# Fewer chains for the last scatter-adds of a mixture-of-experts decoder layer, and one chain read whole

## The edit

Scatters 0 to 24 keep their chains (p mod 3). Scatters 25, 26 and 27 go to the chains that `LAST_CLOSED[(p + 1) % 2]` gives. Chain 1, which ends with scatter 22, is read in four loads of 512 KB, each of two tiles; two are issued as soon as scatter 22 has landed, two after GpSimd has issued its last scatter. VectorE joins its halves in two operations 1024 wide, so that TensorE has three products per tile everywhere. VectorE adds the halves of tiles 0 to 3 ahead of the first row statistics, and those of tiles 4 to 7 between them.

```diff
@@ -58,8 +58,10 @@
 CHAINS = 3
 SUMMED = 4
 SCATTERED = PAIRS - SUMMED
-FIRST_CLOSED = SCATTERED % CHAINS
-LAST_CLOSED = tuple(c for c in range(CHAINS) if c != FIRST_CLOSED)
+FIRST_CLOSED = 1
+LAST_CLOSED = (0, 2)
+TWO_CHAINS = SCATTERED - 3
+CHAIN = [p % CHAINS for p in range(TWO_CHAINS)] + [LAST_CLOSED[(p + 1) % 2] for p in range(SCATTERED - TWO_CHAINS)]
 HALF = NTOK // P // 2
 MARK_FROM = SCATTERED - 5
 NEG = -1.0e30
@@ -257,7 +259,15 @@
         def early_sums(q):
 
             weights_in, count = loaded(MID_FROM + q * LATE_GRP)
-            return weights_in, count + 16
+            return weights_in, count + 32
+
+        def scattered(p):
+
+            return S["scat"][CHAIN[p]], 16 * CHAIN[:p + 1].count(CHAIN[p])
+
+        def closed(c):
+
+            return S["scat"][c], 16 * CHAIN.count(c)
 
         ACCS = 2 * CHAINS
         keys_of_all = con[:, 0:NTOK // 2].bitcast(F16)
@@ -513,24 +523,25 @@
             sp.wait_ge(S["wd_mm"], RING + LATE)
             sp.wait_ge(S["gu"][0], fin_base[0])
             def load_sums(t, c):
-                at = 4 if c == FIRST_CLOSED else 2 * LAST_CLOSED.index(c)
+                at = 2 * LAST_CLOSED.index(c)
                 sp.dma_start(fin[:, t, at:at + 2, :],
                              acc_d[c].rearrange("(r h) d -> r h d", h=2)[t * P:(t + 1) * P]).then_inc(S["gu"][t], 16)
 
-            sp.wait_ge(S["scat"][FIRST_CLOSED], 16 * len(range(FIRST_CLOSED, SCATTERED, CHAINS)))
+            def load_closed(q):
+                for t in range(q * HALF, (q + 1) * HALF, 2):
+                    sp.dma_start(fin[:, t:t + 2, 4:6, :].rearrange("p t h d -> p t (h d)"),
+                                 acc_d[FIRST_CLOSED][t * 2 * P:(t + 2) * 2 * P].rearrange("(t p h) d -> p t (h d)", p=P, h=2)
+                                 ).then_inc(early_sums(q)[0], 16)
+
+            sp.wait_ge(*closed(FIRST_CLOSED))
+            load_closed(0)
             sp.wait_ge(S["zeroed"], 2)
-            for q in range((TILES - HALF) // 2):
-                t = HALF + 2 * q
-                sp.dma_start(fin[:, t:t + 2, 4:6, :].rearrange("p t h d -> p t (h d)"),
-                             acc_d[FIRST_CLOSED][t * 2 * P:(t + 2) * 2 * P].rearrange("(t p h) d -> p t (h d)", p=P, h=2)
-                             ).then_inc(early_sums(q)[0], 16)
+            load_closed(1)
             for c in LAST_CLOSED:
-                sp.wait_ge(S["scat"][c], 16 * len(range(c, SCATTERED, CHAINS)))
+                sp.wait_ge(*closed(c))
             for t in range(TILES):
                 for c in LAST_CLOSED:
                     load_sums(t, c)
-                if t < HALF:
-                    load_sums(t, FIRST_CLOSED)
             for t in range(TILES):
                 sp.wait_ge(S["fout"], t + 1)
                 sp.dma_start(out[t], fin[:, t, 0, :]).then_inc(S["stored"], 16)
@@ -684,11 +695,11 @@
                 pool.wait_ge(S["idx_out"], p + 1)
                 pool.wait_ge(S["yw"], p + 1)
                 if p >= CHAINS:
-
-                    pool.wait_ge(S["scat"][p % CHAINS], 16 * (p // CHAINS))
-                nc.gpsimd.indirect_dma_start(acc_d[p % CHAINS], bass.IndirectOffsetOnAxis(ap=idx_out[:, p:p + 1], axis=0),
+                    sem, count = scattered(p)
+                    pool.wait_ge(sem, count - 16)
+                nc.gpsimd.indirect_dma_start(acc_d[CHAIN[p]], bass.IndirectOffsetOnAxis(ap=idx_out[:, p:p + 1], axis=0),
                                              yw[:, p % YRING, :], None, bounds_check=2 * NTOK - 1, oob_is_err=False,
-                                             compute_op=ALU.add).then_inc(S["scat"][p % CHAINS], 16)
+                                             compute_op=ALU.add).then_inc(scattered(p)[0], 16)
 
             for p in range(SCATTERED):
                 scatter(p)
@@ -934,7 +945,7 @@
             def outputs_moved(p):
                 act.wait_ge(S["wd_mm"], p + 1)
                 if p >= YRING:
-                    act.wait_ge(S["scat"][(p - YRING) % CHAINS], 16 * ((p - YRING) // CHAINS + 1))
+                    act.wait_ge(*scattered(p - YRING))
 
                 nc.scalar.activation(yw[:, p % YRING, :], slot[p % 2][:, 0:D], ACT.Copy, scale=0.5).then_inc(S["yw"], 1)
 
@@ -1472,11 +1483,11 @@
 
             def early_joined(q):
                 dve.wait_ge(*early_sums(q))
-                tiles = slice(HALF + 2 * q, HALF + 2 * q + 2)
+                tiles = slice(q * HALF, (q + 1) * HALF)
                 nc.vector.tensor_tensor(fin[:, tiles, 4], fin[:, tiles, 4], fin[:, tiles, 5], ALU.add).then_inc(S["fpair"], 1)
 
             def halves_added(t):
-                dve.wait_ge(S["gu"][t], fin_base[t] + 16 * (CHAINS if t < HALF else len(LAST_CLOSED)))
+                dve.wait_ge(S["gu"][t], fin_base[t] + 16 * len(LAST_CLOSED))
                 nc.vector.tensor_tensor(fin[:, t, 0:2], fin[:, t, 0:2], fin[:, t, 2:4], ALU.add).then_inc(S["fpair"], 1)
 
             def row_stats(t):
@@ -1495,16 +1506,18 @@
                 nc.vector.tensor_scalar(fshift[:, t:t + 1], fmv[:, t, 0:1], frstd[:, t:t + 1], -1.0, ALU.mult, ALU.mult
                                         ).then_inc(S["fshift"], 1)
 
-            for q in range((TILES - HALF) // 2):
+            for q in range(2):
                 early_joined(q)
-            for i in range(TILES + 2):
+            for t in range(HALF):
+                halves_added(t)
+            for i in range(TILES + 1):
                 if i < TILES:
-                    halves_added(i)
-                if 1 <= i <= TILES:
-                    row_stats(i - 1)
-                    row_moments(i - 1)
-                if i >= 2:
-                    row_shift(i - 2)
+                    row_stats(i)
+                    row_moments(i)
+                if i >= 1:
+                    row_shift(i - 1)
+                if i < TILES - HALF:
+                    halves_added(HALF + i)
 
 
         @block.tensor
@@ -2098,14 +2111,9 @@
                         mm(total_of(t), belongs[:, j, t * P:(t + 1) * P], yparts[:, j, n], j == 0 and n == 0, False)
 
             def sums_added(t):
-                if t < HALF:
-                    pe.wait_ge(S["gu"][t], fin_base[t] + 16 * CHAINS)
-                    for f in (4, 5):
-                        mm(total_of(t), ident, fin[:, t, f], False, False)
-                else:
-                    pe.wait_ge(S["fpair"], (t - HALF) // 2 + 1)
-                    mm(total_of(t), ident, fin[:, t, 4], False, False)
-                pe.wait_ge(S["fpair"], (TILES - HALF) // 2 + t + 1)
+                pe.wait_ge(S["fpair"], t // HALF + 1)
+                mm(total_of(t), ident, fin[:, t, 4], False, False)
+                pe.wait_ge(S["fpair"], t + 3)
                 for f in (0, 1):
                     m = mm(total_of(t), ident, fin[:, t, f], False, f == 1)
                 m.then_inc(S["total"], 1)
```

## The computation

```python
probs = jax.nn.softmax(x @ gate_w.T)                  # 64 experts
w, sel = jax.lax.top_k(probs, 8)
...
h = silu(einsum('ech,ehi->eci', inp, wg)) * einsum('ech,ehi->eci', inp, wu)
out = einsum('eci,eih->ech', h, wd)                   # 64 slots of each expert
...
y = jnp.zeros((T, Hd), x.dtype).at[tok].add(g)        # g: out, weighted
...
x = _layernorm(x + y)
```

## Where the time went without the edit

| what | value |
|---|---|
| median of 3 runs (lowest to highest) | 323.83 us (323.0 to 327.95) |
| the profiled execution, its own time | 323.63 us |
| its span in the profile | 321.7 us |
| busy: PE, DVE, ACT, POOL | 88%, 72%, 47%, 47% |
| DMA rate in 289 to 297 us, 297 to 305 us | 113 GB/s, 372 GB/s |
| granted TensorE clock in the same two | 0.79, 1.00 |

### Its profile

How to read it: one execution, slowest core, us unless ns; L and a number is a source line. 1 busy time by engine, 2 the same in 40 slices (tenths; PEclk the granted TensorE clock), 3 DMA queues, 4 the chain that set the end, 5 groups by cost and what they waited for, 6 DMA issues and landing times.

```text
span 321.7 us, 6037 instructions
## 1 busy us (share of the span) xinstructions
PE 282.9 (88%) x2044; PEld 190.2 (59%) x2044; DVE 232.3 (72%) x546; ACT 152.2 (47%) x276; POOL 150.5 (47%) x160
## 2 busy tenths in 40 slices
PE   8687898899888999789987988677899999979994
PEld 4474554676557667457744655543666666635882
DVE  0849656399966898966898176866888888775375
ACT  1820485226965237944259642620135556862034
POOL 2003023320144573771764626787778877884000
PEclk9999999999999999999999999999999999998998
DMA  7789907299997531271882529996959998667993
GB/s 240 275 210 352 303 4 195 67 291 273 373 385 226 143 124 63 85 215 49 259 335 78 152 64 286 333 324 171 267 156 204 158 160 149 70 75 128 374 365 104
DMA packets 46127, 65.01 MB, mean 202 GB/s; under 512 B 5871, under 2 KB 32236, under 8 KB 46098
## 3 DMA queue, kind: packets, MB, share of 16 engines
q1 hardware_dynamic: 38272, 55.16, 55.3%
q0 software_dynamic: 7104, 8.93, 14.3%
q10 hardware_dynamic: 722, 0.53, 0.6%
HBM read 35.75 MB, written 27.84 MB: 198 GB/s over the span
## 4 chain that ended last, share of the span: by engine, by line
PE 47%; DVE 20%; issue 12%; ACT 8%; POOL 5%; DMA 5%; SPq 2%; POOLq 0%; DVEq 0%; ACTq 0%
PE M L1514 14%; PE O L1514 14%; PE SB L1514 8%; DVE nmax L1066 8%; PE SA L1514 5%; POOL xin_d L594 3%; DMA acc_d<-xp_t,idx_out 3%; ACT probs L725 2%; DMA middle<-router 2%; PE O L2039 2%; SPq L413 1%; ACT early L725 1%; DVE xp L1059 1%; POOL acc_d L689 1%; DVE xmax L1057 1%
## 5 line engine op out<-in xcount | busy, mean ns | idle before, releaser
L594 POOL DMA_INDIRECT xin_d<-row,idx_slot x48 | 47.5, 990 | 26.4 <-issue 12.6
L689 POOL DMA_INDIRECT acc_d<-xp_t,idx_out x28 | 43.3, 1547 | 10.1 <-issue 6.1
L1514 PE MATMUL M<-middle 128*128 128x256 f32 (+3 forms) x144 | 27.1, 369 | 4.7 <-DMA middle<-router 1.4
L1514 PEld LDWEIGHTS M<-middle 128*128 128x128 f32 (+1 forms) x144 | 19.4, 189 | 12.0 <-issue 6.0
L1514 PE MATMUL M<-ones_sq 128*128 128x512 bf16 x89 | 24.9, 404 | 1.4 <-POOL mhalf L546 1.4
L648 POOL TENSOR_TENSOR early<-early 128x1024 f32<-128x1024 f32 x3 | 6.4, 2145 | 38.1 <-ACT early L735 38.1
L1514 PE MATMUL SA<-early 96*128 96x256 bf16 (+1 forms) x128 | 19.4, 274 | 3.2 <-DVE nmax L1066 1.8
L1514 PE MATMUL SB<-early 96*128 96x256 bf16 (+1 forms) x128 | 19.3, 273 | 2.5 <-DVE middle L1012 0.6
L1066 DVE TENSOR_REDUCE nmax<-SB 128x4 f32<-128x1024 f32 x16 | 19.5, 1218 | 2.5 <-PE SB L1514 2.5
L1066 DVE TENSOR_REDUCE nmax<-SA 128x4 f32<-128x1024 f32 x16 | 19.4, 1215 | 2.3 <-PE SA L1514 2.3
L1514 PE MATMUL O<-middle,early 128*128 128x256 f32 (+1 forms) x96 | 19.9, 353 | 0.6 <-DVE middle L1106 0.6
(11 more groups left out here) (308 smaller groups left out, 689.4 us busy)
## 6 DMA issues: line engine op xcount, KB each, us to landing
acc_d<-zeros SPq DMA_DIRECT2D x3, 2048.0 KB, 17.3
early<-early SPq DMA_DIRECT2D x46, 128.0 KB
xin_d<-zeros SPq DMA_DIRECT2D x1, 5136.0 KB, 18.3
early<-acc_d SPq DMA_DIRECT2D x20, 256.0 KB, 5.9
early<-wgu SPq DMA_DIRECT2D x12, 384.0 KB, 4.2
middle<-wgu SPq DMA_DIRECT2D x12, 384.0 KB, 9.1
gu_sb<-wgu SPq DMA_DIRECT2D x8, 384.0 KB, 7.4
early<-wd SPq DMA_DIRECT2D x12, 192.0 KB, 3.0
```

The lines of the kernel that those rows point to most:

```text
L594: nc.gpsimd.indirect_dma_start(xin_d, bass.IndirectOffsetOnAxis(ap=idx[:, t, k:k + 1], axis=0), rows[:, t, 0:ROW], None, bounds_check=SLOT ...
L689: nc.gpsimd.indirect_dma_start(acc_d[p % CHAINS], bass.IndirectOffsetOnAxis(ap=idx_out[:, p:p + 1], axis=0), yw[:, p % YRING, :], None, bo ...
L1514: return nc.tensor.matmul(o, l, r, start=start, stop=stop)
```

## A guess before measuring

The end was a relay from Pool's scatters through ScalarE and VectorE to TensorE. Plus 1.7, plus 1.0, minus 2.4, plus about 0.6 made about 0.9 us slower: 324.7 us, between 322.9 and 326.4.

## Timing with the edit

Run time went up by 0.71%.

| | before | after |
|---|---|---|
| median (lowest to highest), 12 runs each | 325.18 us (323.0 to 330.09) | 327.42 us (325.48 to 329.18) |
| ratio, 95% interval | 1 | 1.0071 (1.0047 to 1.0096) |
| span of the profiled execution | 321.7 us | 325.6 us |

The account below looks back on a forecast made before the run.

Parts of the forecast that it names:

- Scatter 25 follows 24 on one chain and waits for it: Last scatters: 25 waits until 24 has landed, starting near 290.5 instead of 288.4, two microseconds later.
- Scatters landing beside the closed chain's loads: Last scatters beside chain 1's loads: part of about 0.6 us slower, shared with late loads and VectorE's order.
- late loads: Last loads before the final tiles: their lateness is part of a shared cost of about 0.6 us.
- VectorE's order: VectorE joins tiles 0 to 3 ahead of the first statistics, keeping some saving from the end; part of about 0.6 us.
- The low clock behind TensorE's new gap: TensorE before its first complete tile: a second gap probably brings the low clock again, about 1 us more.
- The shorter tail: TensorE's sums of eight tiles: first four lose one product each, 10.4 us against 12.8, saving 2.4 us at most.
- The later last loads: End of kernel: last loads start 2.3 us later, about 298.4 instead of 295.9, and take 11.3 us.

## Looking back

### Why the prediction was wrong

The main cause of the measured outcome: two 512 KB loads of chain 1, issued the moment scatter 22 had completed that chain, run beside scatter 24 and hold it up. It took 7.03 us to land instead of about 3.84, and the buffers of the last outputs, the splits, the membership products and the last scatters all wait behind it. The membership products ended 26.4 us behind the start of scatter 22 instead of 21.5. With these two loads, and the sums they bring, left out of the changed kernel the ratio to the kernel before fell from 1.0071 to 0.9963, some 3.5 us, with the loads behind the last scatter unchanged; with two loads of that size, of other data, added to the kernel before at the same moment it rose from 1 to 1.0127, 4.1 us.

- **"Scatter 25 follows 24 on one chain and waits for it" was a misreading of the code.** The expression `LAST_CLOSED[(p + 1) % 2]` runs over p = 0, 1, 2, not 25, 26, 27: the chains are 25 on 2, 26 on 0, 27 on 2. Scatter 25 waits for 23, 26 for 24, 27 for 25. The step forecast scatter 25, and with it output 31, the last one that ScalarE writes, two microseconds late; with the new chains alone output 31 was 0.8 us late and the kernel at 1.0029 (0.9996 to 1.0063).
- **"Scatters landing beside the closed chain's loads" was the term that was mis-sized, and this is the step that failed.** It was named, but lumped with two others (late loads, VectorE's order) at 0.6 us in all, from no row. It moved the landing of scatter 24 by 3.2 us, held ScalarE for 4.58 us, and cost the kernel before 4.1 us when such loads alone were added to it. It also made the two errors cross: output 31 was 2.1 us late, as forecast, but for another reason, so that agreement is luck, and the real gate was output 30, 3.3 us late (10.8 us behind scatter 22 instead of 7.5), which the prediction left on time.
- **The low clock behind TensorE's new gap was right in kind and too small.** Forecast 1.0 us for a gap of 1.7 us; the gap was 3.48 us, the clock was granted at 0.52 and 0.63 from 296 to 304 us, and from the end of the last split to the end of the membership products it took 2.2 us longer than before. With VectorE's old order in the changed kernel the clock was low too (0.68), but from 292 to 296 us, ahead of TensorE's wait for output 30, and 1.00 from 296 to 304; that run measured 1.0082, no less. So this is no fixed price.
- **The shorter tail was right.** Forecast were 10.4 us instead of 12.8 for TensorE's sums of eight tiles, 2.4 us at most; they took 10.5 us (310.71 to 321.24) instead of 13.0 (304.42 to 317.40). From the first statistics to the end it shrank from 15.35 to 12.8 us, 2.55 us.
- **The later last loads were right in direction only.** They were put at 2.3 us later; they began 18.2 us behind scatter 22 instead of 13.0, 5.2 us later, because scatter 26 waited for scatter 24. VectorE adds the halves of four tiles before the first statistics, so those could not start before tile 3 had landed. TensorE's sums, which started 4.9 us late with the membership products, ran without a wait and ended as VectorE was ready for the last tile, so the two delays fell together and were paid once.
- **The sum and the range.** The forecast was 0.9 us slower, 324.7 us; measured were 327.42 us, and 2.24 us between the medians. The forecast time was put on the median of three runs, 323.83 us; over 12 runs the kernel before has 325.18. Of the 2.7 us between 324.7 and 327.42 about half is this, and half the effect. The range ended at 326.4 and allowed for neither. The direction, and a change within 2%, came as said.

Moving the two loads behind the last scatter didn't repair the change: it measured 1.0078. The hold-up was gone (the membership products ended 22.0 us behind scatter 22), but the same 1 MB then stood ahead of the last loads, VectorE waited for four tiles of these, and the first statistics were as late (28.2 us behind scatter 22 against 28.5). Read early, the 1 MB costs the scatters; read late, it costs the first statistics, at least with VectorE's new order. Late loads with the old order were not run. What an issue between these two moments, for instance behind scatter 25, would measure stays open; with the changed kernel on three chains, where all four loads fall beside scatter 27, for which no output waits (it took 9.70 us to land), the ratio was 1.0008 (0.9972 to 1.0043).

### What to carry to other kernels

Before a load is moved into a time "when the DMA engines are idle", list the small transfers in flight there and who waits for their landing: a bulk load can nearly double the landing time of a scatter that frees a buffer, as here from 3.84 to 7.03 us, and its place should be chosen by whose transfer is next to it. When code assigns work to queues or chains by an index expression, write out the resulting list with the range that it really runs over before costing it. And place a forecast on the ratio, with the run-to-run scatter of the base added to the range.

### What the runs showed that was not expected

- A scatter of 128 rows that alone lands in 3.8 us took 7.0 to 7.1 us beside 1 MB of loads issued at about its own start, and 9.70 us beside 2 MB. While both were under way the loads moved 340 packets and the scatters 73 in 2 us.
- GpSimd's wait for a landing lasts longer than the landing: in the changed kernel scatter 23 landed at 289.99 and scatter 25 started at 290.75, and scatter 24 landed at 295.03 and scatter 26 started at 296.48, 0.76 and 1.45 us later; a scatter with nothing to wait for followed 0.30 us behind the one before it. Why the two differ is not shown.
- What a low clock costs depended on where it fell. Granted at 0.52 and 0.63 while the membership products ran, it made them end 12.1 us behind the last split; granted at 0.68 ahead of TensorE's wait for output 30, in the run with VectorE's old order, it left 9.6 us, no more than before the change (9.9).
